# Keys of all heads by Strassen's seven products ahead of the head loop, kept in DRAM, in a gated cross-attention layer

**Profiler page.** One profiled execution on the slowest core, in us unless ns is written; L12 is line 12 of the kernel. 1 busy time (PEld: TensorE's weight loads), 2 busy tenths in 40 slices (PEclk: granted clock), 3 DMA queues, 4 the chain that ended last, 5 costly groups with the idle time before them and its releaser, 6 DMA issues.

```text
span 907.1 us, 17346 instructions
## 1 busy us (share of the span) xinstructions
PE 880.9 (97%) x5072; PEld 777.7 (86%) x5072; DVE 649.3 (72%) x1259; ACT 441.2 (49%) x1221; POOL 493.8 (54%) x442
## 2 busy tenths in 40 slices
PE   7798999999999999999999999999999999999887
PEld 6687989889898988989898988989898898989775
DVE  5867868767676867767686876767686776769574
ACT  4545535454452546355453545446254635536642
POOL 1237646555564655556464655556465555646870
PEclk9799999999999999999999999999999999999999
DMA  9443645352726334362724435272643536252402
GB/s 254 76 89 74 124 88 95 62 91 73 112 52 114 77 75 93 63 99 52 134 57 91 90 62 92 72 113 52 111 80 72 96 62 100 52 139 49 127 12 82
DMA packets 422786, 79.57 MB, mean 88 GB/s; under 512 B 405616, under 2 KB 409712, under 8 KB 422768
## 3 DMA queue, kind: packets, MB, share of 16 engines
q1 hardware_dynamic: 422768, 79.34, 44.5%
HBM read 60.43 MB, written 18.87 MB: 87 GB/s over the span
## 4 chain that ended last, share of the span: by engine, by line
PE 89%; DVE 4%; ACT 2%; POOL 2%; issue 1%; SPq 1%; DMA 0%; DVEq 0%; POOLq 0%
PE bank L814 76%; PE bank L843 6%; PE bank L844 6%; PE bank L805 1%; DVE stats L1321 1%; POOL acc L552 1%; DVE acc L1304 0%; SPq L338 0%; ACT xT L583 0%; DVE raw L1336 0%; DVE shift L1327 0%; ACT scores_area L782 0%; POOL qkT L471 0%; DMA raw<-in_ctx 0%; POOL pT L477 0%
## 5 line engine op out<-in xcount | busy, mean ns | idle before, releaser
L814 PE MATMUL bank<-wvT,ctxT 128*128 128x256 f32 x1536 | 187.2, 283 | 0.2 <-DVE attn_sum L1069 0.2
L814 PEld LDWEIGHTS bank<-wvT,ctxT 128*128 128x128 f32 x1536 | 185.6, 192 | 0.5 <-DVE attn_sum L1069 0.4
L814 PE MATMUL bank<-xT,wqT 128*128 128x512 f32 x768 | 184.0, 396 | 1.9 <-POOL wkT L465 1.5
L814 PE MATMUL bank<-ctxT,wkT 128*128 128x512 f32 x768 | 180.0, 390 | 0.0
L814 PEld LDWEIGHTS bank<-xT,wqT 128*128 128x128 f32 x768 | 145.8, 192 | 32.4 <-DVE scores_area L1043 1.7
L814 PEld LDWEIGHTS bank<-ctxT,wkT 128*128 128x128 f32 x768 | 144.6, 188 | 30.0
L814 PE MATMUL bank<-woT,attnT 128*128 128x512 f32 x720 | 166.4, 390 | 0.0
L1022 DVE TENSOR_TENSOR qkT<-bank,qkT 128x512 fp32r<-128x512 f32 x128 | 86.2, 683 | 101.5 <-ACT qkT L583 101.5
L814 PEld LDWEIGHTS bank<-woT,attnT 128*128 128x128 f32 x720 | 134.1, 188 | 27.1
L626 ACT ACTIVATE scores_area<-scores_area,neg_max 128x128 f32<-128x128 f32 x256 | 99.5, 391 | 41.2 <-DVE neg_max L1052 41.0
L583 ACT ACTIVATE qkT<-bank 128x512 fp32r<-128x512 f32 x128 | 75.7, 592 | 82.0 <-PE bank L814 79.3
(11 more groups left out here) (83 smaller groups left out, 1308.3 us busy)
## 6 DMA issues: line engine op xcount, KB each, us to landing
blocked_probs<-rows SPq DMA_DIRECT2D x64, 256.0 KB, 2.0
pT_f<-blocked_probs SPq DMA_DIRECT2D x256, 64.0 KB, 2.6
raw<-in_L_xattn_w_k SPq DMA_DIRECT2D x64, 128.0 KB, 3.1
raw<-in_L_xattn_w_v SPq DMA_DIRECT2D x64, 128.0 KB, 3.1
raw<-in_L_xattn_w_q SPq DMA_DIRECT2D x64, 128.0 KB, 3.1
raw<-in_L_xattn_w_out SPq DMA_DIRECT2D x128, 64.0 KB, 2.4
acc<-in_x SPq DMA_DIRECT2D x4, 512.0 KB, 5.8
pos<-in_L_xattn_position_bias SPq DMA_DIRECT2D x16, 128.0 KB, 2.1
```

What stands on the lines that cost most here:

```text
L814: last = nc.tensor.matmul(bank, stationary[s], moving[t], start=(m == 0), stop=(m == n - 1))
```

**Old kernel.**

| | before |
|---|---|
| time, median of 3 runs | 909.17 us (908.75 to 910.0) |
| the profiled execution: its time, its span | 908.94 us, 907.1 us |
| PE busy | 880.9 us (97%), 5072 matmuls |
| PEld busy | 777.7 us (86%) |
| DVE busy | 649.3 us (72%) |
| ACT busy | 441.2 us (49%) |
| POOL busy | 493.8 us (54%) |
| DMA | 79.57 MB, mean 88 GB/s |
| chain that ended last | PE 89%, DVE 4%, ACT 2%, POOL 2% |

**Task.**

```python
h   = layernorm(x)                                    # (8, 128, 512)
xn  = h * rsqrt(mean(h*h) + 1e-5) * ln_weight
q   = (xn  @ w_q.T).reshape(8, 128, 32, 128)          # w_q, w_k, w_v: (4096, 512)
k   = (ctx @ w_k.T).reshape(8, 128, 32, 128)
v   = (ctx @ w_v.T).reshape(8, 128, 32, 128)
s   = einsum('bqhd,bkhd->bhqk', q, k) + position_bias
s   = softmax(where(mask, s, -inf)); s = where(mask, s, 0)
att = einsum('bhqk,bkhd->bqhd', s, v).reshape(8, 128, 4096)
x1  = x + tanh(g_xattn) * (h + att @ w_out.T)
out = x1 + tanh(g_ffn) * (layernorm(x1) @ (w_ffn * scale).T + ffn_bias)
```

**Patch.** The keys leave the loop. Ahead of it stand 16 units, one for each pair of heads, and each multiplies the pair's key weights (256 x 512) by the context (512 x 1024) as 2 x 2 blocks with seven products (Winograd's form of Strassen) of six matmuls. GpSimd forms four sums of weight blocks for each unit, GpSimd and VectorE form four differences of context blocks once, which PE transposes in eight more turns ("TT"). VectorE adds the products into four blocks of 128 x 512, which are stored to DRAM; each head's keys (128 x 1024) are loaded in the loop, and split there by ScalarE and GpSimd. x is normalised and transposed between the units. The two clamps of the softmax, a minimum and a maximum with a constant, become reductions over pairs. Buffers are laid over each other to make room.

```diff
--- before.py
+++ after.py
...
+    PRODUCTS = [1, 2, 6, 5, 7, 4, 3]
+    KEY_WEIGHTS = ["A11", "A12", "S2", "S1", "S3", "A22", "S4"]
...
+    TURNS = []
+    for b in range(HB):
+        TURNS += [("CT", b), ("CT", b + HB)]
+        if b >= 1:
+            TURNS += [("TT", b - 1, 0), ("TT", b - 1, 1)]
+    TURNS += [("TT", HB - 1, 0), ("TT", HB - 1, 1)]
+    CONTEXT_TURNS = len(TURNS)
+    TURNS += [("XT", b) for b in range(B)]
...
+    PROJECTIONS = ([("Q", 0, 0), ("Q", 0, 1)] + quarters("A", 0) + quarters("S", 0)
+                   + [("Q", 1, 0), ("Q", 1, 1)] + quarters("A", 1)
                    + quarters("S", 1) + [("V", j) for j in range(B // 2)])
...
+    BODY_UNITS = [("TO", 0, 0), ("TO", 1, 0), ("TQ", 1, 1), ("TQ", 0, 2), ("TV", 0, 2), ("TV", 1, 2)]
...
+    keys = nc.dram_tensor("keys", [H, P, B * P], F32, kind="Internal").ap()
...
+        def product_bank(product, u):
+            return banks[(len(PRODUCTS) * u + PRODUCTS.index(product)) % 6][:, :]
...
+            def load_keys(pair, s):
+                sp.dma_start(kept_area[:, s, 1, :], keys[2 * pair + s]).then_inc(keys_landed[s], 16)
+            def store_block(name, u):
+                s, half = int(name[1]) - 1, int(name[2]) - 1
+                sp.wait_ge(block_ready[name], u + 1)
+                sp.dma_start(keys[2 * u + s, :, half * 512:(half + 1) * 512],
+                             staged[:, key_blocks.index(name), :]).then_inc(block_stored[name], 16)
...
+            for u in range(UNITS):
+                store_block("C11", u)
+                store_block("C22", u)
+                if u + 3 < UNITS:
+                    sp.wait_ge(kw_turned, 2 * (u + 3))
+                    load_k(u + 3)
+                store_block("C21", u)
+                store_block("C12", u)
...
+                load_keys(i + 2, 0)
...
+            def sum_key_weights(name, u):
+                one, other, op = {"S1": ("A21", "A22", ALU.add), "S2": ("S1", "A11", ALU.subtract),
+                                  "S3": ("A11", "A21", ALU.subtract), "S4": ("A12", "S2", ALU.subtract)}[name]
+                if name == "S1":
+                    pool.wait_ge(kw_turned, 2 * u + 2)
+                if u >= 1 and name in ("S1", "S3"):
+                    pool.wait_ge(kw_ready["S21" if name == "S1" else "S3"], u)
+                if u >= 2 and name == "S4":
+                    pool.wait_ge(kw_ready["A22S4"], u - 1)
+                if name in ("S2", "S4"):
+                    pool.wait_ge(sums_made, 4 * u + (1 if name == "S2" else 2))
+                nc.gpsimd.tensor_tensor(key_weights(name, u), key_weights(one, u), key_weights(other, u),
+                                        op).then_inc(sums_made, 1)
...
+            def key_weights_lo(group, u):
+                flat, hi, lo = key_weight_group(group, u)
+                pool.wait_ge(kw_hi[group], u + 1)
+                nc.gpsimd.tensor_tensor(lo, flat, hi.bitcast(F32), ALU.subtract).then_inc(kw_ready[group], 1)
+            def keys_lo_of(s, pair):
+                for half in range(2):
+                    landed, hi, lo = key_half(s, half)
+                    pool.wait_ge(k_hi_ready, 4 * pair + 2 * s + half + 1)
+                    nc.gpsimd.tensor_tensor(lo, landed, hi.bitcast(F32), ALU.subtract).then_inc(k_ready, 1)
...
+            for u in range(UNITS):
+                key_weights_lo("A22S4", u)
+                if u + 1 < UNITS:
+                    for name in ("S1", "S2", "S3", "S4"):
+                        sum_key_weights(name, u + 1)
+                    for group in ("A1", "S21", "S3"):
+                        key_weights_lo(group, u + 1)
...
-                weight_lo(body_units, ("TK", 1, 1), i)
...
+            def copy_p1(u):
+                act.wait_ge(product_done[1], u + 1)
+                if u >= 1:
+                    act.wait_ge(u2_made, u)
+                nc.scalar.activation(p1, product_bank(1, u), ACT.Copy).then_inc(p1_copied, 1)
+            def keys_hi(s, pair):
+                for half in range(2):
+                    landed, hi, _ = key_half(s, half)
+                    act.wait_ge(keys_landed[s], 16 * pair + 16)
+                    nc.scalar.activation(hi, landed, ACT.Copy).then_inc(k_hi_ready, 1)
...
+            for u in range(UNITS):
+                copy_p1(u)
+                if u + 1 < UNITS:
+                    key_weights_hi("A1", u + 1)
+                if u == 3:
+                    act.wait_ge(var_ready, 1)
+                    nc.scalar.activation(std[:, :], var_eps[:, :], ACT.Sqrt).then_inc(std_ready, 1)
+                if u == 4:
+                    act.wait_ge(var_ready, 2)
+                    nc.scalar.activation(rms[:, :], hvar[:, :], ACT.Sqrt).then_inc(std_ready, 1)
+                if 4 <= u < 4 + B:
+                    normalize_x(u - 4)
+                if u + 1 < UNITS:
+                    key_weights_hi("S21", u + 1)
+                if 5 <= u < 5 + B:
+                    turn_hi(("XT", u - 5))
+                if u + 1 < UNITS:
+                    key_weights_hi("S3", u + 1)
+                    key_weights_hi("A22S4", u + 1)
...
+            def scores(part, s, j, pair, i=0):
                 step = ("S", s, j)
-                pe.wait_ge(evacuated, part.fillable(step, ("Q", s, j // 2), ("K", s, j // 2), i=i))
+                pe.wait_ge(evacuated, part.fillable(step, ("Q", s, j // 2), i=i))
+                pe.wait_ge(k_ready, 4 * pair + 2 * s + j // 2 + 1)
                 for b in (2 * j, 2 * j + 1):
                     last = two_pass(banks[part.bank(step)][:, (b % 2) * 2 * P:(b % 2 + 1) * 2 * P],
-                                    both(qkT, lambda t: t[:, 0, b * P:(b + 1) * P]),
-                                    qkT_whole[:, :, 1, b * P:(b + 1) * P])
+                                    both(qT, lambda t: t[:, b * P:(b + 1) * P]),
+                                    kT[:, s, :, b * P:(b + 1) * P])
...
+            def multiply(product, u):
+                group, used, value = {1: ("A1", block_ready["C11"], u), 2: ("A1", u2_made, u),
+                                      6: ("S21", block_ready["C22"], u), 5: ("S21", u3_made, u),
+                                      7: ("S3", block_ready["C21"], u), 4: ("A22S4", block_ready["C12"], u),
+                                      3: ("A22S4", p1_copied, u + 1)}[product]
+                pe.wait_ge(kw_ready[group], u + 1)
+                if value >= 1:
+                    pe.wait_ge(used, value)
+                name, rows_T, quarter = OPERANDS[product]
+                w = KEY_WEIGHTS.index(name)
+                m = 0
+                for c in range(2):
+                    for s, t in ((0, 0), (0, 1), (1, 0)):
+                        last = nc.tensor.matmul(product_bank(product, u), kw[s][:, w, c, :], quarter(rows_T[t], c),
+                                                start=(m == 0), stop=(m == 5))
+                        m += 1
+                last.then_inc(product_done[product], 1)
+            for step in TURNS[:CONTEXT_TURNS]:
+                turn(step)
+            pe.wait_ge(turned_split, CONTEXT_IN)
+            for u in range(UNITS):
+                for product in PRODUCTS:
+                    if u == 0 and product == 6:
+                        pe.wait_ge(turned_split, CONTEXT_TURNS)
+                    multiply(product, u)
+                    if product == 7 and 5 <= u < 5 + B:
+                        turn(("XT", u - 5))
...
-                for half in range(2):
-                    project(body, ("K", 0, half), i)
...
-                    nc.vector.tensor_reduce(found_max[:, cols], probs[:, cols, :], mybir.AxisListType.X,
+                    nc.vector.tensor_reduce(found_max[:, cols, 0], probs[:, cols, :], mybir.AxisListType.X,
                                             ALU.max, negate=True).then_inc(max_found, 1)
                     dve.wait_ge(max_found, 2 * head + half + 1)
-                    nc.vector.tensor_scalar_min(neg_max[:, cols], found_max[:, cols],
-                                                LEAST_MAX).then_inc(max_ready, 1)
+                    nc.vector.tensor_reduce(neg_max[:, cols], found_max[:, cols, :], mybir.AxisListType.X,
+                                            ALU.min).then_inc(max_ready, 1)
 
...
-                nc.vector.tensor_scalar_max(safe_sums[:, cols], sums[:, cols], LEAST_SUM).then_inc(sums_safe, 1)
+                nc.vector.tensor_reduce(safe_sums[:, cols], sums[:, cols, :], mybir.AxisListType.X,
+                                        ALU.max).then_inc(sums_safe, 1)
...
+            def t_rows_of(b):
+                near, far = ctx_tile[b], ctx_tile[b + HB]
+                dve.wait_ge(ctx_landed[b], 16)
+                dve.wait_ge(ctx_landed[b + HB], 16)
+                half = D // 2
+                for at, one, other, made in ((1, far[:, 0:half], near[:, 0:half], 0),
+                                             (2, far[:, half:D], far[:, 0:half], 0),
```

(179 more changed lines are left out.)

526 lines of the change are left out of this document (252 added, 274 removed).

**After the run.** Slower: a run takes 1.4% more time than it did.

The changed kernel takes 923.09 us (median of 4 runs, 922.84 to 924.94) against 909.59 us before (4 runs, 908.75 to 911.88): a ratio of 1.0145, with a 95% interval of 1.0126 to 1.0164. The profiled execution took 923.04 us, its span is 921.3 us.

What follows compares the result with a forecast made beforehand. The prediction took TensorE's matmul time as the limit. With the start's cost and gain set against each other, 909.2 - 22.5 (matmuls saved) + 1 (new waits) = 888 us, between 880 and 900 us.

Steps and rivals of the forecast that it cites:

- The matmuls saved: Keys on TensorE: 42 matmuls replace 48 for each pair of heads, so 96 go at 0.234 us each, worth 22.5 us.
- The key stage: New units of 42 key matmuls: 9.8 us of PE each, with VectorE's 6.0 us and GpSimd's 7.1 us fitting beside it.
- The start: Before the loop: eight more transpose turns cost 6.7 us of PE; normalising x under the products returns some 7 us.
- The loop: the step that failed: Loop pass shrinks from 53.0 to about 41.75 us of PE; GpSimd's 33 us and VectorE's 31 to 33 us still fit.
- all new waits: Allowance for waits that the change brings into the kernel: 1 us in total.
- The rival that was named: DRAM traffic in key units: 11.5 us each, sixteen units add 27 us, kernel 915 us; slower had chance 0.07.
- The bounds: Softmax bounds of four columns on VectorE, 0.69 us against 0.18 us for a reciprocal of that size, become cheaper.

**Why the prediction was wrong.**

The prediction was 888 us (880 to 900) and the kernel took 923.09 us: it forecast a gain of 21 us and there was a loss of 13.5 us. The main cause, shown by a run: once the keys' matmuls had left the loop, the order of VectorE's instructions let a softmax chain end later than the matmuls beside it, which cost 2.0 us in each of 13 like passes (43.0 us where 41.0 us of matmuls are left), 26.4 us in all. With two reorderings on VectorE and nothing else (a transpose of probabilities moved behind the attention sums, a transpose of the second head's query weights ahead of a split of queries), a pass took 41.00 us and the kernel 894.8 us, 1.7% less than before the change.

- **The matmuls saved.** Predicted: 96 matmuls fewer, 22.5 us. Measured: 174.8 us of key matmuls before and 154.0 us after, 20.8 us. One key matmul took 0.227 us in either kernel (10.88 us for 48, 9.52 us for 42), a little less than the 0.234 us of the sum, which makes 21.8 us for 96. The first pair's keys were slower in both, by 0.7 us before and by 1.7 us after, where the first 12 matmuls took 4.44 us instead of 2.72, at a mean granted clock of 0.62. Right in kind, 1.7 us too large.
- **The key stage.** Predicted: a unit is limited by PE (9.8 us), and VectorE (6.0 us) and GpSimd (7.1 us) fit beside it. Measured: 9.52 us a unit, PE without a gap, VectorE busy 7.50 us of it (1.9 us of them on the statistics of x) and GpSimd 7.35 us. Right.
- **The start.** Predicted: eight more turns cost 6.7 us and moving x under the products gives 7 us back. Measured: all that precedes the first pass, without the keys, fell from 57.7 to 52.5 us, 5 us better than forecast; the transposes of x took 12.4 us of it before and 3.8 us after.
- **The loop: the step that failed.** The prediction set the busy time of each engine (GpSimd 33 us, VectorE 31 to 33 us) against the 41.75 us that a pass has left, and concluded "Both still fit". Their sums do fit: 31.7 and 28.9 us were measured. But a sum of busy time says nothing of when a step may start, and the forecast took PE's matmuls for the whole length of a pass. From the end of the first head's scores to the start of the values, the chain runs through score sums, exponentials, reciprocals, GpSimd's scaling, VectorE's transposes and the attention sums, in part only since VectorE takes them in that order. In one such pass of the changed kernel, the one that begins at 431.24 us, that stretch takes 11 us (440.67 to 451.72). PE had 14.7 us of work beside that chain before (queries, keys, attention, scores: 5.44 + 5.44 + 1.91 + 1.91) and 9.3 us after. The prediction put 1 us down for all new waits; the 13 like passes alone lost 26.4 us, of the 35 us between forecast and result. (It also took the 53 us of a window for a pass, which was 51.88 us before.)
- **The first pass and the end**, 7.9 and 5.9 us more, look to be of the same kind in the trace, but no run shows their cause: with both reorderings the first pass still took 52.1 us, after 52.7. Here splits of keys, which the change brought in, do stand in the chain. In the first pass VectorE waits 7.80 us for GpSimd's scaling, which stands behind splits of keys that wait 5.18 us for ScalarE, and PE then waits 4.68 us for a split of queries:

```profile
203.88 2.57 POOL L658 TENSOR_TENSOR kT<-kept_area,kT 128x512 fp32r<-128x512 f32 x2 [5.18 <-ACT kT L863]
...
212.09 0.71 DVE L1323 STREAM_TRANSPOSE rows<-scores_area 128x512 f32<-128x512 f32 x1 [7.80 <-POOL scores_area L601]
...
220.04 0.57 PE L1057 MATMUL bank<-kT,qT 128*128 128x256 f32 x1 [4.68 <-DVE qT L1265]
```

  PE then ran its scores at a granted clock of 0.50, the lower of its two levels (1.2 GHz), after it had been busy for 2.60 us from 212 to 219 us: 16 matmuls took 3.6 us instead of 1.9. In the epilogue PE waits 2.2 us for GpSimd to scale the feed-forward weights, which it did not before.
- **The rival that was named.** Slower by traffic through DRAM, which was to stretch a unit from 9.8 to 11.5 us: the units took 9.52 us (193 GB/s, DMA share 0.72) and PE did not wait for the DMA in them, and with key loads and key splits left out of the loop the pass stayed at 43.00 us and the kernel took 919.6 us. The slower end came, for another reason.
- **The bounds.** The change also turned two clamps of the softmax, a minimum and a maximum with a constant, into reductions over pairs. The prediction saw this as a few microseconds less of VectorE. With the minimum and the maximum put back the kernel took 966.3 us, 43 us more: they lie on the very chain that limits the pass, and behind the longer waits of every second pass the granted clock was lower for a time. In the pass that is left they are worth about twice the 20.8 us that the seven products save. What they alone do to the kernel before was not tried.

The Trainium skill, in "PSUM — Partial Sum Buffer", section "Engine vs sequencer instructions", calls the queues of ScalarE, VectorE and GpSimd strictly first in, first out. The trace agrees: the attention sums stood 1.08 us behind a transpose that waited for GpSimd, and moving that transpose behind them took 1.43 us from the pass.

**What to carry to other kernels.**

When a change takes matmuls out of a loop that TensorE limits, the work taken out was also the cover of the chains beside it: compare, between each pair of dependent groups on TensorE, the time of the chain with the matmuls that are left there (here 11 us with 9.3 us), not the sums of busy time. Where an engine that is far from busy is named as the wait's end, look at what stands ahead of the awaited instruction in its order: an instruction that itself waits and that nothing near needs can go behind it. Here two such moves, with no work taken away, made a change that was 1.5% slower into one that is 1.7% faster.

**What the runs showed of the hardware.**

A minimum of four columns with a constant took VectorE 0.99 us in the mean over 64; one that took 2.13 us ended with the GpSimd instruction that had begun 0.06 us before it. A reduction over pairs that gives the same minimum took 0.16 us in each of 64. The Trainium skill, in "SBUF — State Buffer", section "Who interferes with whom", says that such an operation of one tensor with a scalar can take the port pair that VectorE shares with GpSimd, so that the later of the two waits for the other's end, and that a reduction never does on this chip; the 2.13 us and the 0.16 us agree. With this minimum, and a maximum like it, put back, a kernel of 923 us took 43 us longer; for instructions of four columns that was not expected.
